# Attention with transposed probabilities in place of a second, transposed score product

## What was changed

The scores are computed once, with queries on the partitions. The maximum is found, and exp is taken of the same PSUM tile with the negative maximum as its per-partition bias. The masked probabilities are then transposed on TensorE, one key tile at a time, through two slots of the same PSUM tile, and ScalarE copies each back over its place in `PTb`. A slot of the V ring has 129 columns for each head, the last of them the `validb` column, so that one product gives output and row sum; the load of a slot writes 16 pieces of 128 values on each partition, and VectorE fills in the columns. The ring's load for a query tile is waited for before its first scores.

```diff
-    R1 = sba("R1", [128, 34816], BF16)
+    R1 = sba("R1", [128, 34960], BF16)
...
+    def ring_dma(l):
+        sl = l % NKT
+        dst = bass.AP(R1.tensor, VSL * sl, [[34960, 128], [129, 16], [1, 128]])
+        src_ = bass.AP(vhbm.tensor, l * 128 * D, [[D, 128], [128, 16], [1, 128]])
+        return p.dma("gpsimd", dst, src_, RNG)
+
+    def ring_validcol(l):
...
+        ring_ld[l] = p.op("vector", lambda e, d=vdst, s=vsrc: e.tensor_copy(out=d, in_=s),
+                          ins=[vb], out=vdst, sem=cv)
+
+    def ring_load(l):
+        ldv = ring_dma(l)
+        p.wait("vector", RNG, ldv)
+        ring_validcol(l)
+
+    ldv0 = None
     for l in range(NKT):
-        ring_ld[l] = p.dma("gpsimd",
-                           vring[:, 2048 * (l % NKT):2048 * (l % NKT) + 2048],
-                           bass.AP(vhbm.tensor, l * 128 * D, [[D, 128], [1, 2048]]), RNG)
+        ldv0 = ring_dma(l)
+    p.wait("vector", RNG, ldv0)
+    for l in range(NKT):
+        ring_validcol(l)
...
     for j in range(NQ):
         if j >= 1:
             p.wait("gpsimd", ct, ring_guard[j - 1])
-            ring_ld[j + 8] = p.dma(
...
-        red = {}
-        for h in range(NH):
...
-        p.wait("tensor", RNG, ring_ld[j + 8])
+            ring_load(j + 8)
+        p.wait("tensor", cv, ring_ld[j + 8])
         mk_of = {}
-
-        def emit_ST(h):
+        ev_last = {}
+
+        def emit_S(h):
...
+            for (off, n) in ((0, 512), (512, 512), (1024, 128)):
+                ctm = p.op("tensor", lambda e, ps=ps, q=q_ap, kb=kbase, o=off, n=n:
+                           e.matmul(ps[:, o:o + n], q, kT[:, kb + o:kb + o + n],
+                                    start=True, stop=True),
+                           sem=(ct if off == 1024 else None))
+            p.wait("vector", ct, ctm)
+            red = p.op("vector", lambda e, ps=ps, h=h: e.tensor_reduce(
+                out=nmaxs[:, h:h + 1], in_=ps[:, 0:1152], axis=AX.X, op=ALU.max,
+                negate=True), ins=[ps[:, 0:1152]], out=nmaxs[:, h:h + 1], sem=cv)
             PT = PTb[:, 1152 * par:1152 * (par + 1)]
-            p.wait("scalar", ct, ctst)
+            p.wait("scalar", cv, red)
...
-            expv = p.op("scalar", lambda e, ps=ps, PT=PT: e.activation(
-                out=PT, in_=ps[:, 0:1152], func=AF.Exp), ins=[ps[:, 0:1152]], out=PT,
-                sem=cs)
-            bank_guard[par] = (cs, expv)
+            expv = p.op("scalar", lambda e, ps=ps, PT=PT, h=h: e.activation(
+                out=PT, in_=ps[:, 0:1152], func=AF.Exp, bias=nmaxs[:, h:h + 1]),
+                ins=[ps[:, 0:1152], nmaxs[:, h:h + 1]], out=PT, sem=cs)
...
+        def emit_TR(h):
+            par = h % 2
+            psb = psAb if par == 0 else psBb
+            PT = PTb[:, 1152 * par:1152 * (par + 1)]
+            slots = (psb[:, 0:128], psb[:, 1024:1152])
+            p.wait("tensor", cv, mk_of[h])
+            evl = {}
+            for l in range(NKT):
+                slot = slots[l % 2]
+                if l >= 2:
+                    p.wait("tensor", cs, evl[l - 2])
+                tv = p.op("tensor", lambda e, s=slot, PT=PT, l=l: e.transpose(
+                    s, PT[:, 128 * l:128 * (l + 1)], identb[:]), sem=ct)
+                p.wait("scalar", ct, tv)
+                dst = PT[:, 128 * l:128 * (l + 1)]
+                evl[l] = p.op("scalar", lambda e, s=slot, dd=dst: e.copy(dd, s),
+                              ins=[slot], out=dst, sem=cs)
+            ev_last[h] = evl[NKT - 1]
+            bank_guard[par] = (cs, evl[NKT - 1])
+
         def emit_PV(h):
...
-            p.wait("tensor", cv, mk_of[h])
+            p.wait("tensor", cs, ev_last[h])
...
             for l in range(NKT):
                 sl = (j + l) % NKT
-                p.op("tensor", lambda e, pc=pc, PT=PT, l=l, sl=sl, h=h: e.matmul(
-                    pc[:, 0:128], PT[:, 128 * l:128 * (l + 1)],
-                    vring[:, 2048 * sl + 128 * h:2048 * sl + 128 * (h + 1)],
-                    start=(l == 0), stop=(l == NKT - 1)))
-            ctpv = None
-            for l in range(NKT):
-                ctpv = p.op("tensor", lambda e, pc=pc, PT=PT, l=l, j=j: e.matmul(
-                    pc[:, 128:129], PT[:, 128 * l:128 * (l + 1)],
-                    validb[:, j + l:j + l + 1], start=(l == 0), stop=(l == NKT - 1)),
+                vr = bass.AP(R1.tensor, VSL * sl + 129 * h, [[34960, 128], [1, 129]])
+                ctpv = p.op("tensor", lambda e, pc=pc, PT=PT, l=l, vr=vr: e.matmul(
+                    pc[:, 0:129], PT[:, 128 * l:128 * (l + 1)], vr,
+                    start=(l == 0), stop=(l == NKT - 1)),
...
-        emit_ST(0)
+        emit_S(0)
         for h in range(1, NH):
-            emit_ST(h)
+            emit_S(h)
+            emit_TR(h - 1)
             emit_PV(h - 1)
+        emit_TR(NH - 1)
         emit_PV(NH - 1)
```

More of the change, by code:

```diff
@@ L155, in build_nc @@
     m8 = (i_np[None, :] >= i_np[:, None]).astype(bfdt)
-    masks_dram = nc.inline_tensor(np.concatenate([m0, m8], axis=1), name="masks_c")
+    m0q = (i_np[:, None] < i_np[None, :]).astype(bfdt)
+    m8q = (i_np[:, None] >= i_np[None, :]).astype(bfdt)
+    masks_dram = nc.inline_tensor(np.concatenate([m0q, m8q], axis=1), name="masks_c")
     ident_dram = nc.inline_tensor(np.eye(128, dtype=bfdt), name="ident_c")
@@ L194, in build_nc @@
     psC2 = psDb.bitcast(F32)
+    psAb = psA.bitcast(BF16)
+    psBb = psB.bitcast(BF16)
     psCb = psC.bitcast(BF16)
     xlnT = R1
-    cosb = R1[:, 32768:33792]
-    sinb = R1[:, 33792:34816]
+    cosb = R1[:, 32912:33936]
+    sinb = R1[:, 33936:34960]
     vring = R1
-    o_sb_base = NKT * 2048
+    VSL = 2064
+    o_sb_base = NKT * VSL
     kT = R2
@@ L548, in build_nc @@
     ring_ld = {}
+    def ring_dma(l):
[4 more added lines that the diff above has]
+    def ring_validcol(l):
+        sl = l % NKT
+        vdst = bass.AP(R1.tensor, VSL * sl + 128, [[34960, 128], [129, 16], [1, 1]])
+        vb = validb[:, l:l + 1]
+        vsrc = bass.AP(vb.tensor, vb.offset, [[list(vb.ap[0])[0], 128], [0, 16], [1, 1]])
+        ring_ld[l] = p.op("vector", lambda e, d=vdst, s=vsrc: e.tensor_copy(out=d, in_=s),
[5 more added lines that the diff above has]
+    ldv0 = None
     for l in range(NKT):
-        ring_ld[l] = p.dma("gpsimd",
-                           vring[:, 2048 * (l % NKT):2048 * (l % NKT) + 2048],
-                           bass.AP(vhbm.tensor, l * 128 * D, [[D, 128], [1, 2048]]), RNG)
+        ldv0 = ring_dma(l)
+    p.wait("vector", RNG, ldv0)
+    for l in range(NKT):
+        ring_validcol(l)
     bank_guard = [None, None]
@@ L559, in build_nc @@
         if j >= 1:
-            sl = (j + 8) % NKT
             p.wait("gpsimd", ct, ring_guard[j - 1])
-            ring_ld[j + 8] = p.dma(
-                "gpsimd", vring[:, 2048 * sl:2048 * sl + 2048],
-                bass.AP(vhbm.tensor, (j + 8) * 128 * D, [[D, 128], [1, 2048]]), RNG)
-        red = {}
-        for h in range(NH):
[L567 to L606, removed]
@@ L607, in build_nc @@
-        nm2 = nm[1]
-        nm2_prev = nm2
-        p.wait("tensor", RNG, ring_ld[j + 8])
+            ring_load(j + 8)
+        p.wait("tensor", cv, ring_ld[j + 8])
         mk_of = {}
-        def emit_ST(h):
+        ev_last = {}
+        def emit_S(h):
             par = h % 2
@@ L617, in emit_ST @@
                 p.wait("tensor", c, v)
-            if h == 0:
-                p.wait("tensor", cs, nm2)
+            q_ap = qT[:, 1024 * h + 128 * j:1024 * h + 128 * (j + 1)]
             kbase = 2048 * h + 128 * j
-            q_ap = qT[:, 1024 * h + 128 * j:1024 * h + 128 * (j + 1)]
-            ctst = None
-            for l in range(NKT):
[L624 to L631, removed]
+            ctm = None
+            for (off, n) in ((0, 512), (512, 512), (1024, 128)):
[7 more added lines that the diff above has]
+                negate=True), ins=[ps[:, 0:1152]], out=nmaxs[:, h:h + 1], sem=cv)
             PT = PTb[:, 1152 * par:1152 * (par + 1)]
-            p.wait("scalar", ct, ctst)
+            p.wait("scalar", cv, red)
             if pt_guard[par] is not None:
@@ L652, in emit_PV @@
             PT = PTb[:, 1152 * par:1152 * (par + 1)]
-            p.wait("tensor", cv, mk_of[h])
+            p.wait("tensor", cs, ev_last[h])
             if psc_guard[par] is not None:
                 p.wait("tensor", cs, psc_guard[par])
+            ctpv = None
             for l in range(NKT):
                 sl = (j + l) % NKT
-                p.op("tensor", lambda e, pc=pc, PT=PT, l=l, sl=sl, h=h: e.matmul(
-                    pc[:, 0:128], PT[:, 128 * l:128 * (l + 1)],
-                    vring[:, 2048 * sl + 128 * h:2048 * sl + 128 * (h + 1)],
-                    start=(l == 0), stop=(l == NKT - 1)))
-            ctpv = None
-            for l in range(NKT):
-                ctpv = p.op("tensor", lambda e, pc=pc, PT=PT, l=l, j=j: e.matmul(
-                    pc[:, 128:129], PT[:, 128 * l:128 * (l + 1)],
```

(7 more changed lines are left out.)

## What the kernel has to compute

```python
def _L0_attn_ref(hidden_states, Wqkv, q_norm_w, k_norm_w, Wo):
    qkv = hidden_states @ Wqkv
    q, k, v = jnp.split(qkv, 3, axis=-1)
    q = rmsnorm(q, q_norm_w)
    k = rmsnorm(k, k_norm_w)
    ...
    q = rope(q, cos, sin)
    k = rope(k, cos, sin)
    mask = (q_idx >= k_idx) & (q_idx - k_idx <= WINDOW - 1)
    scores = jnp.einsum('bqhd,bkhd->bhqk', q, k) * scale
    scores = jnp.where(mask[None, None, :, :], scores, jnp.float32(-jnp.inf))
    probs = jax.nn.softmax(scores, axis=-1)
    o = jnp.einsum('bhqk,bkhd->bqhd', probs, v).reshape(b, s, h)
    return o @ Wo

x = x + _L0_attn_ref(_layernorm(x, axis=-1), ...)
x = x + _L0_ffn_ref(_layernorm(x, axis=-1), L0_ffn_weight, L0_ffn_rram_variation)
```

## Baseline

| what | value |
|---|---|
| time, median of 2 runs | 3223.48 us (3219.77 to 3227.19) |
| profiled execution: time / span of its slowest core | 3223.9 us / 3221.9 us |
| TensorE matmul busy | 1875.8 us (58%) |
| VectorE busy | 644.1 us (20%) |
| ScalarE busy | 865.4 us (27%) |
| mean granted TensorE clock, all cores | 0.668 to 0.671 |
| one load of a V slot (512 KB), issue to landing | 5.5 us |
| scaling of one head's output (L675), ScalarE | 0.37 us |
| attention: first score matmul / last output matmul | 1573.4 us / 2476.5 us |

### Its profile

The page is one execution under the profiler, slowest core; times in us unless marked ns, Lnnn a source line. Parts: engine busy times, 40 slices in busy tenths (PEclk is TensorE's granted clock), DMA queues, the critical chain, the costliest instruction groups (busy, mean ns, idle before and its releaser), DMA issues. The chain is left out here.

```text
span 3221.9 us, 30496 instructions; the slowest of 8 cores (3202.2 to 3221.9 us)
## 1 busy us (share of the span) xinstructions
PE 1875.8 (58%) x9517; PEld 894.6 (28%) x9600; DVE 644.1 (20%) x1300; ACT 865.4 (27%) x1696; POOL 80.3 (2%) x153
## 2 busy tenths in 40 slices
PE   1224777413356324777798899889888646213333
PEld 0111333201122111333354445445445222001111
DVE  0001000033310041000213331331331122222222
ACT  4672111553301332111122122122223200442222
POOL 0000000000000000111100000000000000000000
PEclk9999888755568656888755555555555678556666
DMA  3211111000021102222200000000001232013333
GB/s 106 74 71 59 52 53 46 0 0 1 20 92 59 39 0 69 77 79 70 79 8 1 8 7 1 7 7 8 1 8 47 76 108 85 1 46 124 123 124 106
DMA packets 72828, 156.23 MB, mean 48 GB/s; under 512 B 12992, under 2 KB 12992, under 8 KB 70368
## 3 DMA queue, kind: packets, MB, share of 16 engines
q1 hardware_dynamic: 62016, 120.61, 11.7%
q0 software_dynamic: 10656, 33.67, 2.9%
HBM read 137.47 MB, written 16.78 MB: 48 GB/s over the span
## 5 line engine op out<-in xcount | busy, mean ns | idle before, releaser
L401 PE MATMUL psA<-wchunk,R 128*128 128x512 bf16 x1253 | 328.6, 416 | 288.9 <-DVE wchunk L384 287.6
L243 PE MATMUL psD<-identb,ropeo 128*128 128x128 bf16 x320 | 84.3, 264 | 488.2 <-DVE ropeo L485 254.9
L401 PE MATMUL psB<-wchunk,R 128*128 128x512 bf16 x1254 | 292.2, 383 | 1.5 <-issue 0.2
L401 PEld LDWEIGHTS psA<-wchunk,R 128*128 128x128 bf16 x1280 | 131.2, 104 | 469.7 <-issue 341.3
L847 PE MATMUL psA<-wchunk,R 128*128 128x512 bf16 x251 | 67.0, 425 | 215.8 <-DVE wchunk L834 161.6
L243 PEld LDWEIGHTS psD<-identb,ropeo 128*128 128x128 bf16 x320 | 33.6, 105 | 539.6 <-issue 539.6
L401 PEld LDWEIGHTS psB<-wchunk,R 128*128 128x128 bf16 x1280 | 127.3, 99 | 158.4 <-issue 13.0
L624 PE MATMUL psA<-R 128*128 128x128 bf16 x576 | 164.0, 285 | 9.9 <-ACT wstgB L604 9.9
L384 DVE CAST wchunk<-wstgA 128x512 bf16<-128x512 f32 x96 | 41.0, 427 | 638.1 <-PE psB L401 423.2
L624 PE MATMUL psB<-R 128*128 128x128 bf16 x576 | 164.2, 285 | 0.0
L247 ACT COPY R<-psD 128x128 bf16<-128x128 bf16 x384 | 102.2, 266 | 216.0 <-PE psC L243 141.0
(11 more groups left out here) (120 smaller groups left out, 2416.2 us busy)
## 6 DMA issues: line engine op xcount, KB each, us to landing
wstgA<-wqkv SPq DMA_DIRECT2D x96, 256.0 KB, 2.8
wstgB<-wqkv SPq DMA_DIRECT2D x96, 256.0 KB, 2.9
wchunk<-x_all SPq DMA_DIRECT2D x16, 1024.0 KB, 4.7
vhbm<-PTb POOLq DMA_DIRECT2D x64, 128.0 KB, 2.1
R<-vhbm POOLq DMA_DIRECT2D x16, 512.0 KB, 5.5
wstgA<-wo SPq DMA_DIRECT2D x32, 256.0 KB, 2.9
wstgB<-wo SPq DMA_DIRECT2D x32, 256.0 KB, 2.9
R<-x_all POOLq DMA_DIRECT2D x32, 256.0 KB, 2.9
```

Of the source, the lines that this page charges most:

```text
L243: tv = pl.op("tensor", lambda e, s=slot, x=src_ap: e.transpose(s, x, identb[:]), sem=ct)
L401: ctm = pl.op("tensor", lambda e, d=d, t=t, ps=ps: e.matmul(ps, xlnT[:, lhs_col(t, d):lhs_col(t, d) + 128], wchunk[:, 512 * d:512 * (d + 1 ...
```

## A guess before measuring

The prediction took TensorE as attention's limit before, and a serial chain across engines as its limit after. It summed 3223 + 274 (chain) + 64 (exposed V loads) = 3561 us, predicting 3560 us, range 3430 to 3680.

## On the chip

Slower: a run takes 11.4% more time than it did.

| | before | after |
|---|---|---|
| median of the timed runs | 3220.09 us (10 runs, 3213.34 to 3285.56) | 3602.05 us (11 runs, 3565.59 to 3652.51) |
| ratio | | 1.1141, 95% interval 1.109 to 1.1191 |
| profiled execution: time / span of the slowest core | 3223.9 / 3221.9 us | 3570.75 / 3568.8 us |
| core 6: start to first score matmul | 1571.3 us | 1603.5 us |
| core 6: attention, from there to the last scaling of an output | 903.6 us | 1193.6 us |

The medians hold some runs in which the cores of one die were slower; the ratio leaves those out, and puts the changed kernel at 3220.09 x 1.1141 = 3588 us. It is slower, as forecast, and that lies within the forecast range of 3430 to 3680 us. Of the 359.5 us that core 6 lost, 290.0 lie in the attention loop, 32.2 ahead of its first scores, and 37.3 in stages whose code is the same (20 to 37 us on the eight cores).

A forecast was written before the change was run, and what follows sets the result against it.

The forecast's parts named there:

- The chain: Attention loop: scores, maximum, exp, copies and output product follow one another without overlap, 8.7 us a head, 1114 us: +274 us.
- The time of the kernel before: Attention stage before the change: 5.10 us main loop plus 1.46 us score pass, 6.56 us a head, 840 us for 128.
- The exposed loads of V: Start of each query tile: V load in the open in 256-byte pieces, 8 us for each of eight tiles, +64 us.
- The lower bound: Attention stage: relieved TensorE granted more clock, scores and output product saving about 1.1 us a head, 140 us; bound 3430 us.
- The way to the other side: Attention loop: ScalarE copies head h-1 during the maximum of h, 5.1 us a head, about 3040 us; chance of faster 0.03.

## Looking back

### Why the prediction was right, and where its terms were off

**The main cause.** The changed kernel is 11.4% slower because its heads no longer overlap. ScalarE's program has the exp of one head ahead of the nine copies of the transposed probabilities of the head before. Exp waits for its maximum, the maximum for its scores, the scores for TensorE to be through with an output product, and that product for copies. Moving the copies ahead of exp, with not an instruction added or taken away, brought attention from 1193.6 to 876.4 us on the same core, and the kernel's ratio to the one before from 1.114 to 1.016. That is the order's price: 317 us of the stage, more than the 290 us that the stage had lost. ScalarE (506 and 508 us busy) and TensorE (529 and 533 us) worked as long in both.

The trace bears this out link by link: in the changed kernel scores, maximum, exp, nine copies and output product of neighbouring heads follow one another in 8.88 us, and exp stands 292 us in all waiting for the maximum. With a maximum over half of the keys a head fell from 8.87 to 8.26 us, by what the reduction lost, on an engine busy 18% of the time. The Trainium skill has a rule for the queue: by the section "Tensor Engine Instruction (MATMUL, LD_WEIGHTS)" of its page "Perfetto Trace Analysis", "ACT/DVE/GPSIMD are strict FIFO". The trace agrees: two transposes lay ready in PSUM from 1715.8 us on, and their copies started at 1718.58, right behind the exp.

**The chain.** The prediction expected just this order to make one chain of scores, maximum, exp, copies and output product, at 8.7 us a head. It held, mechanism and number: 8.87 measured. The copies were forecast at 3.6 us from the same ping-pong of transposes and copies elsewhere in the trace and took 3.55. Exp was 1.13 us in the kernel before and 1.22 with a bias column; that and longer hand-offs make the rest.

**The time of the kernel before** was counted too low. The forecast set the new chain against 6.56 us a head (main loop and score pass), 840 us. The stage took 903.6 us, because each query tile also turned its maxima into rows, filled and drained: the first copy of such a row comes every 112.8 us, where 16 heads make 105.0. The change removes these 62 us too, and the forecast did not credit them.

**The exposed loads of V** were forecast at 64 us with the first fill. They were about 82. Leaving out the seven reloads took 50 us off the stage, 7.2 at each border between two tiles. And the first scores came 32.2 us later, since VectorE's validity columns wait for all nine first loads, and the scores for these columns; the score pass had covered the loads. The pieces of 256 bytes have a part in this that the forecast did not see in the trace of before. It started from 5.5 us a load, a median that mixes the nine first loads with the seven reloads. A reload by itself took 3.5 us in rows of 4 KB and 5.9 in the small pieces; the nine first loads were in after about 17 us before and 30 after, where GpSimd stood still for 14.2 us behind the seventh. By these figures some 30 of the 82 us are an estimate of what the small pieces cost (7 x 2.4 and 13), the rest being loads that nothing covers.

**How the sum came out close.** The forecast was 62 us too high for what it did not credit to the kernel before. It was too low by 18 for the loads, by 22 for the chain (0.17 x 128), by 9 for fill and drain at seven borders, and by the 37 us behind attention that nobody forecast. That 3560 lies within 1% of 3588 us is therefore partly luck; the direction and the size of the loss rest on the chain, which was right.

**The lower bound** of 3430 us allowed for TensorE being granted more clock once relieved. It was not: the granted clock in the stage was 0.50, 1.2 GHz, at 787.67 us busy of 870 before and at 529.27 of 1185 after.

**The way to the other side**, as the prediction saw it, was a ScalarE that copies one head while the maximum of the next is found, at 5.1 us a head and about 3040 us. Built, by moving the copies ahead of exp, it took 6.15 us a head and 3259 us in the profiled run. Two things were missing there. Exp, the masks, the first transposes and their copies are still a chain, 2.51 us from the start of exp to the first copy, in which ScalarE does little else. And the 3040 us left out the loads in the open, 64 us by the forecast's own count; the slower stages behind attention came on top.

**What nobody forecast**: 37.3 us more behind attention on core 6 (20 to 37 on the eight cores), in code that the change leaves alone, where weight loads land in 3.2 instead of 2.6 us (3.0 to 3.3 instead of 2.6 to 3.1 on the eight cores). The shift of the tensors in SBUF by 288 bytes is not the cause: alone in the kernel before it gave a ratio of 1.0015 (0.9975 to 1.0055), and undone in the changed kernel it left these stages at 765 to 775 us. The moment in the run is not the cause either: with the copies ahead of exp attention ends when it did in the kernel before, within 2 us, and these stages take 764 to 777 us. The new ring and the joined output product, put into the kernel before, bring about half of it, 746 to 762 us against 730 to 745. The cause stays open. It is a tenth of the loss.

### What to carry to other kernels

Before counting what an engine is spared, write down each engine's program order over two neighbouring iterations and follow the waits round: where an instruction that waits for the other engines stands ahead of work that is ready, the durations add and busy shares say nothing. Price the loop as that sum, and then move the ready work ahead of the waiting instruction; here that one move was worth 317 us. A pass that looks redundant may also be what hides a load: with the score pass gone, 7 us of loading stood open at every later tile and 32 ahead of the first. And read a transfer's time where it runs alone: the median over all loads, 5.5 and then 6.0 us, hid a rise from 3.5 to 5.9.

### What the runs showed of the hardware that was not expected

- Nearly halving TensorE's busy share in the attention stage (91% to 45%) did not bring its granted clock up: 0.50 in both.
- Widening each output product from 128 to 129 columns and dropping nine products of one column saved 0.23 us a head (5.10 to 4.87), not the 0.36 that the rows of before had suggested.
- Running alone, a 512 KB load in 2,048 pieces of 256 bytes landed in 5.9 us, against 3.5 us in 128 rows of 4 KB (medians of seven on core 6; 5.7 to 6.0 against 3.4 to 3.5 on the eight cores), and its issue on GpSimd took 1.15 us instead of 0.53. With nine such loads in a row the 16 DMA engines were busy half as long again for the same 4.72 MB (62.7% against 41.0% of 35 us), and GpSimd stood still for 14.2 us behind the seventh, waiting for nothing that the profile shows. The Trainium skill's page "DMA: Bandwidth & Descriptors", section "Why small descriptors are slow (HBM only)", names 27% as the fixed overhead of a 256-byte piece, beside a cost of descriptor data that it gives in bytes. The rise measured here, 53% of the engines' time, is above that figure.
- A shift of all load targets behind the first tensor by 288 bytes cost nothing that these runs can measure (ratio 1.0015, 0.9975 to 1.0055). The weight loads of the output product landed in 2.6 to 2.9 us with it and in 2.6 to 3.1 without (medians on the eight cores).
